# Where the edge stage of a graph network ends: order of loads, splits and norm rows before the first node tile

## The chip, the cores and the metric

The kernel runs on one core of one Trainium2 chip. The metric is the device time of one execution in microseconds. A core has five engines that run side by side, each through its own list of instructions: PE (TensorE, matmuls), DVE (VectorE), ACT (ScalarE), POOL (GpSimd) and SP (SyncE, which here only issues DMAs). They wait for one another by semaphores.

## The reference, cut to what matters

```python
x = x + gnn(layernorm(x), src, dst, edge_attr)     # 10000 nodes x 512, 2500 edges
x = x + ffn(layernorm(x))                          # 8 experts of 32, top 2, and a shared one
...
# gnn(h):
m   = relu(concat(h[src], edge_attr) @ W1.T + b1) @ W2.T + b2
agg = segment_sum(m, dst)
gi, gh = agg @ W_ih.T + b_ih, h @ W_hh.T + b_hh
r, z = sigmoid(i_r + h_r), sigmoid(i_z + h_z)
n = tanh(i_n + r * h_n)
h_new = (1 - z) * n + z * h
return h + gamma * (h_new - run_mean) * rsqrt(run_var + eps) + beta
```

## The kernel before, in words

**Two stages.** The edge stage takes the 20 tiles of 128 edges in five groups of four (`SUP = 4`), computes messages, sums those of one destination, and multiplies the sums by `W_ih` into rows of three gates (r, z, n, 512 columns each). These rows go to a table in HBM, `gates_in`. The node stage takes the 79 tiles of 128 nodes: it gathers each node's gate row from that table (`gather`, an indirect DMA that POOL issues, line 1346), adds `x @ W_hh` (scaled by the layer norm's rstd, with the mean already taken out of the weights), runs the gates, the norm and the experts, and stores the tile.

**Split products.** Every fp32 operand of a matmul is split into a high part (ACT copies it to `fp32r`: `whh_hi`, `x_hi`, `f1_hi`, `f2_hi`) and a low part (raw minus high, on DVE or POOL: `whh_lo`, `x_lo`, `f1_lo`, `f2_lo`). A product is three matmuls: hi by hi, hi by lo, lo by hi.

**The order is written by hand.** Each engine's instructions run in the order of its source. Nothing is planned at run time; an instruction that waits holds up all behind it on its engine, and a DMA that waits holds up all behind it on SP's queue. What matters here is the end of the edge stage, after the last message sums (semaphore `agg`):

- PE runs the last twelve products, three gates (q) for each of the tiles c = 16 to 19 (line 1265, 12 matmuls each), then waits for the sums of gates up to tile 18 and for all four `whh_lo` chunks (lines 1303 and 1304), and begins the node stage.
- DVE adds each product to the carried rows (`take_gates`, line 984) into `late_out` or `g_out`. Between these adds stand the four low splits of `W_hh` (`whh_lo_of`, helper line 909) and, after tile 17's adds, the two `x_low` (line 526) for the first two node tiles.
- POOL subtracts the mean from the four chunks of `W_hh` (line 782, `whh_centred`); then, as node-stage work, it makes the first tile's rstd and shift (`norm`, lines 1355 to 1361), takes the slots of tiles 0 and 1 (line 1340), waits for all twelve late stores (`late_stored`, line 1371), gathers tiles 0 and 1, and adds `bn_shift` to `x_h` (line 1390).
- ACT runs `first_norm` of tile 0 (lines 494 to 502: mean and variance), the high parts of `W_hh` chunks 0 and 1, `first_norm` of tile 1, the two `x_high` (line 520), the high parts of chunks 2 and 3 (line 788), then `first_rows` of tile 0 (lines 509 and 512). `first_norm` of tile 1 waits until POOL has made tile 0's shift.
- SP loads chunks 2 and 3 of `W_hh` (line 662), stores the twelve late gate pieces one by one (line 666, each waits for its add), then loads the experts' weights: `f1_raw` (592 KB), `f2_raw` (512 KB) and, behind a wait for the last product, `f2_last` (256 KB; lines 669 to 672). `f2_last` lies in space that the edge stage's operands hold until then.

**The node stage** is a list of periods, one for each tile (`periods`, line 464); in period t each engine does parts of several tiles. PE runs the gates r, n and half of z of tile t, a transpose, the other half of z, and the experts' products of older tiles. `b_z` is one PSUM bank: the z product of tile t+1 waits until tile t's chain on DVE (lines 1547, 1549, 1551, 1555, which use that bank) has made `x1`. That chain follows from `r_pre` (DVE, line 1589, needs the gathered row) through `r_gate` (ACT sigmoid, line 1446), `r_hn` and `n_pre` (POOL, 1398 and 1402), `n_gate` (ACT tanh, 1464) and `h_n` (POOL, 1408). In the period of tile 0 (`p.first(0)`) ACT also makes `f1_hi` and `f2_hi` (lines 1453 and 1455) and DVE runs `split_of_experts` (lines 1485 to 1493: `f1_lo`, the cast of `f2_last`, `f2_lo`, and the last row block of `f2_hi`).

Of the kernel before, what the change touches and what calls it, by code (L numbers as in the profile page):

```python
# [22 lines left out]
F32 = mybir.dt.float32  # L23
# [7 lines left out]
P = 128  # L31
# [3 lines left out]
def gnn_ffn(nc, x, src, dst, dst_rows, dst_back, attr_t, w1t, b1, w2t, b2, wih_t, whh_t, whh, x_cols, b_ih, b_hh, gamma, beta,  # L35
# [34 lines left out]
    def place(name, shape, dt=F32):  # L70
        size = 4
        for n in shape[1:]:
            size *= n

        step = ALIGN if dt == F32R else 32
        at = (cursor[0] + step - 1) // step * step
        cursor[0] = (at + size + 31) // 32 * 32
        return nc.alloc_sbuf_tensor_at(name, list(shape), dt, offset=at)
# [246 lines left out]
    rstd = {1: place("rstd1", [R, UNROLL]), 2: place("rstd2", [R, 2])}  # L325
    shift = {k: place(f"shift{k}", [R, 2]) for k in (1, 2)}
    one_rstd = place("one_rstd", [R, 2])

    late_out = [place("late_out0", [R, G3]), nc.alloc_sbuf_tensor_at("late_out1", [R, G3], F32, offset=region_msg)]
    assert cursor[0] <= region_e + 4 * (2 * K1 + 2 * DK) * SW  # L330
# [16 lines left out]
    hid_hi = place("hid_hi", [P, KF * R], F32R)  # L347
    hid_lo = place("hid_lo", [P, (KF - 1) * R], F32R)

    f2_last = nc.alloc_sbuf_tensor_at("f2_last", [P, D], F32, offset=cursor[0])  # L350
    f2_last_hi = nc.alloc_sbuf_tensor_at("f2_last_hi", [P, D], F32R, offset=cursor[0] + 4 * D)
    y = place("y", [R, 2, D])
    top = place("top", [R, 8])
# [161 lines left out]
    def x_high(act, p):  # L515

        s = p.slot(1)
        act.wait_ge(cols_in[s], 16 * (p.turn(1) + 1))
        wait_from(act, z_prod, p.t)
        act.activation(x_hi[:, s, :], x_raw[:, s, :], ACT.Copy).then_inc(x_hi_done, 1)  # L520
# [46 lines left out]
    with nc.Block() as block:  # L567
        @block.sync
        def _(sp):
# [85 lines left out]
            sp.dma_start(node_slot[:, :], slot_of_node[0:N, :].rearrange("(p t) o -> p (t o)", t=NT))\  # L655
                .then_inc(table_in, 16)


            for n in range(GS, GS + 2):
                sp.wait_ge(carried[n], 16)  # L660
            for k in range(2, DK):
                sp.dma_start(whh_raw[:, k, :], whhv[:, k, :]).then_inc(whh_in[k], 16)
            for c in range(EC - SUP, EC):
                for q in range(3):
                    sp.wait_ge(g_added, 3 * c + q + 1)
                    sp.dma_start(gates_in[R + c * R:R + (c + 1) * R, q * D:(q + 1) * D],
                                 out_of(c)[:, q * D:(q + 1) * D]).then_inc(late_stored, 16)
            sp.wait_ge(agg, EC)
            sp.dma_start(f1_raw[:, :, 0:F1], f1v).then_inc(f1_in, 16)
            sp.dma_start(f2_raw[:, :, :], f2v[:, 0:FW, :]).then_inc(f2_in, 16)  # L670
            sp.wait_ge(g_prod, 3 * EC)
            sp.dma_start(f2_last[:, :], f2v[:, FW, :]).then_inc(f2_in, 16)
            sp.wait_ge(bn_back, 16 * (2 + len(rows_of_biases)))

        @block.gpsimd
# [110 lines left out]
        def _(act):  # L786
            def hi_of(hi, raw):
                return act.activation(hi, raw, ACT.Copy)
# [103 lines left out]
                    sums_of_whh(2 * g - 3)  # L892

            act.wait_ge(iotas, 9)
            for k in range(DK):
                if k == 0:
                    first_norm(act, Period(0, -FIRST - 2))
                if k == 2:
                    first_norm(act, Period(0, -FIRST - 1))
                    for j in range(2):  # L900
                        x_high(act, Period(0, j - FIRST - 1))
                act.wait_ge(whh_centred, k + 1)
                hi_of(whh_hi[:, k, :], whh_raw[:, k, :]).then_inc(whh_hi_done, 1)
            first_rows(act, Period(0, -FIRST - 1))

        @block.vector
        def _(dve):
# [264 lines left out]
                lo_of(whh_lo[:, k, :], whh_raw[:, k, :], whh_hi[:, k, :]).then_inc(whh_lo_done, 1)  # L1172

            last = EC - SUP
            for q in range(3):
                take_gates(last, q)
            for q in range(3):
                take_gates(last + 1, q)
                if q < 2:
                    whh_lo_of(q)  # L1180
            for j in range(2):
                x_low(dve, Period(0, j - FIRST - 1))
            for q in range(3):
                take_gates(last + 2, q)
                if q > 0:
                    whh_lo_of(q + 1)
            for q in range(3):
                take_gates(last + 3, q)

        @block.tensor  # L1190
        def _(pe):
# [144 lines left out]
        def _(pool):  # L1336
# [27 lines left out]
            def body(p):  # L1364
                t = p.t
                if p.first(1):

                    pool.wait_ge(table_in, 16)
                    slots(p, 1)
                    slots(p, 2)  # L1370
                    pool.wait_ge(late_stored, 16 * 3 * SUP)
                    gather(p, 1)
                    gather(p, 2)
                    for s in range(2):
                        pool.memset(hid[:, s, HE + 3 * V:KF * P], 0.0).then_inc(hid_set, 1)
                    pool.memset(extra[:, V - 1:V], 0.5).then_inc(hid_set, 1)
                if p.has(1) and not p.early(1):
                    x_low(pool, p)
                if p.has(-1):
                    norm(p, -1, 2)  # L1380
                if p.has(-2):
                    s = p.slot(-2)
                    pool.wait_ge(extra_hi_done, t - 1)
                    pool.tensor_tensor(hid[:, s, HE + 2 * V:HE + 3 * V], extra[:, :], hid[:, s, HE:HE + V],  # L1384
                                       ALU.subtract).then_inc(extra_lo_done, 1)
                if p.has(1):
                    s = p.slot(1)
                    pool.wait_ge(x_h_done, t + 2)
                    wait_from(pool, x1_done, t)
                    pool.tensor_tensor(x_h_b[:, s, :], x_h[:, s, :], bn_shift[:, :], ALU.add).then_inc(x_h_b_done, 1)  # L1390
                if p.has(2) and not p.early(2):
                    pool.wait_ge(gates_loaded[p.slot(0)], 16 * (p.turn(0) + 1))
                    slots(p, 2)
                if p.has(0):
                    s = p.slot(0)
                    pool.wait_ge(r_done, t + 1)
                    pool.wait_ge(hn_done, t + 1)
                    pool.tensor_tensor(r_hn[:, :], r_gate[:, :], hn[:, s, :], ALU.mult).then_inc(r_hn_done, 1)  # L1398
                    wait_from(pool, n_done, t)
                    pool.wait_ge(gates_loaded[s], 16 * (p.turn(0) + 1))  # L1400
                    pool.wait_ge(r_hn_done, t + 1)
                    pool.tensor_tensor(n_pre[:, :], r_hn[:, :], gates[:, s, 2 * D:G3], ALU.add).then_inc(n_pre_done, 1)  # L1402
                if p.has(0):
                    s = p.slot(0)
                    pool.wait_ge(n_done, t + 1)
                    pool.wait_ge(h_done, t + 1)
                    wait_from(pool, z_h_n_done, t)
                    pool.tensor_tensor(h_n[:, :], h[:, s, :], n_gate[:, s, :], ALU.subtract).then_inc(h_n_done, 1)  # L1408

                if p.has(2):  # L1410
                    norm(p, 2, 1)
                    if p.has(0):
                        pool.wait_ge(n_pre_done, t + 1)
                        pool.wait_ge(r_pre_done, t + 1)
                        pool.wait_ge(z_pre_done, t + 1).then_inc(held["pool"], 1)
                    if not p.early(2):
                        gather(p, 2)
# [4 lines left out]
        def _(act):  # L1422
            def body(p):
# [23 lines left out]
                if p.has(-1):  # L1447
                    act.wait_ge(h2_turned, t)
                    wait_from(act, f1_prod, t - 1)
                    act.activation(h2_hi[:, :], b_th2[:, 0:DK * R], ACT.Copy).then_inc(h2_hi_done, 1)  # L1450
                if p.first(0):
                    act.wait_ge(f1_in, 16)
                    act.activation(f1_hi[:, :, 0:F1], f1_raw[:, :, 0:F1], ACT.Copy).then_inc(f_hi_done, 1)
                    act.wait_ge(f2_in, 32)
                    act.activation(f2_hi[:, 0:FW, :], f2_raw[:, :, :], ACT.Copy).then_inc(f_hi_done, 1)
                if p.has(-2):
                    act.wait_ge(hid_turned, t - 1)
                    wait_from(act, f2_prod, t - 2)
# [21 lines left out]

        @block.vector
        def _(dve):
            def split_of_experts(dve):
                dve.wait_ge(f_hi_done, 1)
                dve.tensor_tensor(f1_lo[:, :, 0:F1], f1_raw[:, :, 0:F1], f1_hi[:, :, 0:F1].bitcast(F32), ALU.subtract)\
                    .then_inc(f_lo_done, 1)
                dve.wait_ge(f2_in, 32)
                dve.tensor_copy(f2_last_hi[:, :], f2_last[:, :]).then_inc(f2_step, 1)
                dve.wait_ge(f_hi_done, 2)
                dve.tensor_tensor(f2_lo[:, :, :], f2_raw[:, :, :], f2_hi[:, 0:FW, :].bitcast(F32), ALU.subtract)\  # L1490
                    .then_inc(f_lo_done, 1)
                dve.wait_ge(f2_step, 6)
                dve.scalar_tensor_tensor(f2_hi[:, FW, :], f2_last_hi[:, :].bitcast(F32), is_lo[:, 1:2], f2_last[:, :],
                                         ALU.mult, ALU.add).then_inc(f_lo_done, 1)

            def products_of_n(dve, p):
                s = p.slot(1)
                dve.wait_ge(n_prod, p.t + 2)
# [12 lines left out]
            def body(p):  # L1511
# [5 lines left out]
                if p.has(0):  # L1517
# [3 lines left out]
                    dve.wait_ge(rstd_done[1], t + 1)  # L1521
                    dve.scalar_tensor_tensor(z_pre[:, :], b_z[0:R, :], rstd[1][:, p.slot4(0):p.slot4(0) + 1],
                                             gates[:, s, D:2 * D], ALU.mult, ALU.add).then_inc(z_pre_done, 1)
                if p.first(0):
                    split_of_experts(dve)
                if p.has(-2):
                    dve.wait_ge(hid_hi_done, t - 1)
                    dve.tensor_tensor(hid_lo[:, :], b_thid[:, 0:(KF - 1) * R],  # L1528
# [180 lines left out]
```

## Time and profile before

| what | value |
| --- | --- |
| median of 3 runs | 1357.15 us (1357.03 to 1357.21) |
| the profiled execution's own time | 1355.57 us |
| its span, first to last instruction | 1353.7 us |
| PE busy | 1311.4 us, 97% of the span |
| DVE, POOL, ACT busy | 938.5, 837.4, 749.4 us |
| mean granted TensorE clock | 0.99 of full speed |

The span is cut by stage: the edge stage ends near 357 us, the node stage fills the rest. PE's busy share in the page's 40 slices is 9 tenths or more from the end of the edge stage to the end but for one slice, the one from 372 us, which shows 7 tenths. PE's granted clock shows 7 tenths in the same slice. A timeline row gives the start, the duration, the engine and line, and in brackets how long the engine sat idle before it and which instruction ended that.

### The profile page before, as it was taken

The numbers are of one execution on the slowest core, as the hardware profiler recorded it, in microseconds if no ns is written. First come the engines' busy times: TensorE is split into PE (matmuls) and PEld (weight loads), VectorE is DVE, ScalarE is ACT, GpSimd is POOL, SyncE is SP. The second block draws the span as 40 slices with busy tenths as digits, with TensorE's granted clock in tenths as the row PEclk, the third lists the DMA queues.
The fourth block names the chain that finished last, engine by engine and source line by source line (L and its number), as shares of the span: only waits on it lengthen the run. The fifth ranks groups of instructions, "written<-read, shape, count | busy, mean of one in ns | idle before, by whom it ended". The sixth has DMA issues, their size and how long they took to land. (4 is left out here: it accounts for less than half of the span.)

```text
span 1353.7 us, 22871 instructions
## 1 busy us (share of the span) xinstructions
PE 1311.4 (97%) x6420; PEld 1103.4 (82%) x6420; DVE 938.5 (69%) x2117; ACT 749.4 (55%) x1744; POOL 837.4 (62%) x1121
## 2 busy tenths in 40 slices
PE   6999999999979999999999999999999999999996
PEld 5778888888758888888888888888888888888884
DVE  5576344233377778777777777778877787777775
ACT  4521323212366666666666666666666666666652
POOL 4211142203487777777777777777777777777771
PEclk9999999999979999999999999999999999999997
DMA  8223544246524334343433333343334343333420
GB/s 320 78 78 106 174 156 137 94 143 225 219 81 138 130 126 138 117 137 126 132 121 135 126 130 133 123 137 125 134 119 137 124 132 127 129 130 126 139 95 31
DMA packets 62865, 179.58 MB, mean 133 GB/s; under 512 B 9329, under 2 KB 9969, under 8 KB 62705
## 3 DMA queue, kind: packets, MB, share of 16 engines
q1 hardware_dynamic: 46912, 99.20, 21.2%
q0 software_dynamic: 15920, 79.97, 17.7%
q8 instruction: 17, 0.28, 0.1%
q14 instruction: 16, 0.12, 0.0%
HBM read 141.86 MB, written 37.29 MB: 132 GB/s over the span
## 5 line engine op out<-in xcount | busy, mean ns | idle before, releaser
L1609 PE MATMUL bank<-whh_hi,x_hi 128*128 128x512 f32 x948 | 377.3, 398 | 11.7 <-DVE x L1555 10.6
L1609 PE MATMUL bank<-whh_hi,x_lo 128*128 128x512 f32 x948 | 370.6, 391 | 0.0
L1609 PE MATMUL bank<-whh_lo,x_hi 128*128 128x512 f32 x948 | 370.2, 391 | 0.0
L1609 PEld LDWEIGHTS bank<-whh_hi,x_hi 128*128 128x128 f32 x948 | 178.6, 188 | 47.6 <-DVE x L1555 11.0
L1609 PEld LDWEIGHTS bank<-whh_hi,x_lo 128*128 128x128 f32 x948 | 178.4, 188 | 38.0
L1609 PEld LDWEIGHTS bank<-whh_lo,x_hi 128*128 128x128 f32 x948 | 178.7, 189 | 34.4
L1408 POOL TENSOR_TENSOR h_n<-h,n_gate 128x512 f32<-128x512 f32 x79 | 104.0, 1317 | 64.2 <-ACT n_gate L1464 64.2
L1355 POOL TENSOR_TENSOR rstd<-var_eps,minus_half 128x1 f32<-128x1 f32 x158 | 90.0, 570 | 65.0 <-DVE var_eps L484 64.7
L1346 POOL DMA_INDIRECT gates<-gates_in,slot_at x79 | 85.3, 1079 | 60.2 <-issue 46.2
L1402 POOL TENSOR_TENSOR n_pre<-r_hn,gates 128x512 f32<-128x512 f32 x79 | 102.7, 1300 | 13.3 <-POOL r_hn L1398 13.2
L1515 DVE TENSOR_TENSOR h_lo<-bank,h_hi 128x512 fp32r<-128x512 f32 x79 | 54.6, 692 | 79.9 <-ACT h_hi L1450 79.9
L1398 POOL TENSOR_TENSOR r_hn<-r_gate,hn 128x512 f32<-128x512 f32 x79 | 101.0, 1279 | 4.1 <-ACT r_gate L1446 2.5
L1390 POOL TENSOR_TENSOR x_h_b<-x_h,bn_shift 128x512 f32<-128x512 f32 x79 | 102.1, 1293 | 1.6 <-ACT x_h L512 1.6
L526 POOL TENSOR_TENSOR x_lo<-x_lo_raw,x_hi 128x512 fp32r<-128x512 f32 x77 | 100.7, 1308 | 2.5
L1646 PE MATMUL bank<-f_hi,h_hi 128*128 128x296 f32 x316 | 101.4, 321 | 0.8 <-DVE h_lo L1515 0.8
L1265 PE MATMUL bank<-wih_hi,a_hi 128*128 128x512 f32 x240 | 94.1, 392 | 1.8 <-DVE g_out L984 1.8
L1646 PE MATMUL bank<-f_lo,h_hi 128*128 128x296 f32 x316 | 94.8, 300 | 0.0
L1646 PE MATMUL bank<-f_hi,h_lo 128*128 128x296 f32 x316 | 94.7, 300 | 0.0
L1265 PE MATMUL bank<-wih_lo,a_hi 128*128 128x512 f32 x240 | 93.4, 389 | 0.0
L1265 PE MATMUL bank<-wih_hi,a_lo 128*128 128x512 f32 x240 | 93.4, 389 | 0.0
L1450 ACT ACTIVATE h_hi<-bank 128x512 fp32r<-128x512 f32 x79 | 47.4, 600 | 74.5 <-PE bank L531 74.4
L697 POOL DMA_INDIRECT g_out<-gates_in,carry_at x14 | 13.4, 954 | 120.0 <-DMA gates_in<-g_out 92.7
(186 smaller groups left out, 3124.8 us busy)
## 6 DMA issues: line engine op xcount, KB each, us to landing
xt<-in_x SPq DMA_DIRECT2D x79, 256.0 KB, 2.8
x_lo_raw<-in_x_cols SPq DMA_DIRECT2D x79, 256.0 KB, 2.7
out<-y SPq DMA_DIRECT2D x79, 256.0 KB, 2.0
gates_in<-g_out SPq DMA_DIRECT2D x16, 768.0 KB, 3.9
wih_lo_raw<-in_wih_t SPq DMA_DIRECT2D x4, 768.0 KB, 15.2
whh_rows<-in_whh SPq DMA_DIRECT2D x4, 768.0 KB
whh_lo_raw<-in_whh_t SPq DMA_DIRECT2D x4, 768.0 KB, 7.8
gates_in<-late_out SPq DMA_DIRECT2D x6, 256.0 KB, 7.1
```

Of the source, the lines that this page charges most:

```text
L526: eng.tensor_tensor(x_lo[:, s, :], x_raw[:, s, :], x_hi[:, s, :].bitcast(F32), ALU.subtract)\
L1265: last = pe.matmul(to[0:R, :], a[:, k, j * R:(j + 1) * R], w[:, k, q * D:(q + 1) * D], start=n == 0, stop=n == 3 * DK - 1)
L1346: pool.indirect_dma_start(out=gates[:, s, :], out_offset=None, in_=gates_in, in_offset=bass.IndirectOffsetOnAxis(ap=slot_at[:, s:s + 1], a ...
L1355: pool.tensor_tensor(rstd[which][:, of:of + 1], var_eps[which][:, :], minus_half[0:R, 0:1], ALU.pow)\
L1390: pool.tensor_tensor(x_h_b[:, s, :], x_h[:, s, :], bn_shift[:, :], ALU.add).then_inc(x_h_b_done, 1)
L1398: pool.tensor_tensor(r_hn[:, :], r_gate[:, :], hn[:, s, :], ALU.mult).then_inc(r_hn_done, 1)
L1402: pool.tensor_tensor(n_pre[:, :], r_hn[:, :], gates[:, s, 2 * D:G3], ALU.add).then_inc(n_pre_done, 1)
L1408: pool.tensor_tensor(h_n[:, :], h[:, s, :], n_gate[:, s, :], ALU.subtract).then_inc(h_n_done, 1)
L1450: act.activation(h2_hi[:, :], b_th2[:, 0:DK * R], ACT.Copy).then_inc(h2_hi_done, 1)
L1515: dve.tensor_tensor(h2_lo[:, :], b_th2[:, 0:DK * R], h2_hi[:, :].bitcast(F32), ALU.subtract)\
L1609: last = pe.matmul(to[0:R, :], a[:, s, k * R:(k + 1) * R], w[:, k, q * D:(q + 1) * D], start=n == 0, stop=n == 3 * DK - 1)
L1646: last = pe.matmul(b_f1[0:R, 0:F1], a[:, k * R:(k + 1) * R], w[:, k, 0:F1], start=n == 0, stop=n == 3 * DK - 1)
```

## The change

- The loads of `f1_raw`, `f2_raw` and `f2_last` are issued ahead of the twelve late stores; `f2_last` gets a place of its own, so it needs no wait for the last product.
- On ACT, `first_norm` of tile 0 and both `x_high` come first, then all four high parts of `W_hh`, `f1_hi`, `first_norm` of tile 1, `first_rows` of tile 0, `f2_hi`, and one new sigmoid of a 128 x 1 tile into a scratch (`warm`).
- On DVE, both `x_low` come before the adds of tile 16; `f1_lo` comes after tile 19's first add, and the rest of the experts' split after its last add. All of it leaves the period of tile 0.
- On POOL, tile 0's `x_h_b` and tile 1's `norm` come between the slots and the wait for the late stores.

```diff
+    f2_last = place("f2_last", [P, D])
+    warm = place("warm", [R, 1])
...
-    f2_last = nc.alloc_sbuf_tensor_at("f2_last", [P, D], F32, offset=cursor[0])
...
             for k in range(2, DK):
                 sp.dma_start(whh_raw[:, k, :], whhv[:, k, :]).then_inc(whh_in[k], 16)
+            sp.wait_ge(agg, EC)
+            sp.dma_start(f1_raw[:, :, 0:F1], f1v).then_inc(f1_in, 16)
+            sp.dma_start(f2_raw[:, :, :], f2v[:, 0:FW, :]).then_inc(f2_in, 16)
+            sp.dma_start(f2_last[:, :], f2v[:, FW, :]).then_inc(f2_in, 16)
             for c in range(EC - SUP, EC):
...
-            sp.wait_ge(agg, EC)
-            sp.dma_start(f1_raw[:, :, 0:F1], f1v).then_inc(f1_in, 16)
-            sp.dma_start(f2_raw[:, :, :], f2v[:, 0:FW, :]).then_inc(f2_in, 16)
-            sp.wait_ge(g_prod, 3 * EC)
-            sp.dma_start(f2_last[:, :], f2v[:, FW, :]).then_inc(f2_in, 16)
...
             act.wait_ge(iotas, 9)
+            first_norm(act, Period(0, -FIRST - 2))
+            for j in range(2):
+                x_high(act, Period(0, j - FIRST - 1))
             for k in range(DK):
-                if k == 0:
-                    first_norm(act, Period(0, -FIRST - 2))
-                if k == 2:
-                    first_norm(act, Period(0, -FIRST - 1))
-                    for j in range(2):
-                        x_high(act, Period(0, j - FIRST - 1))
                 act.wait_ge(whh_centred, k + 1)
                 hi_of(whh_hi[:, k, :], whh_raw[:, k, :]).then_inc(whh_hi_done, 1)
+            act.wait_ge(f1_in, 16)
+            act.activation(f1_hi[:, :, 0:F1], f1_raw[:, :, 0:F1], ACT.Copy).then_inc(f_hi_done, 1)
+            first_norm(act, Period(0, -FIRST - 1))
             first_rows(act, Period(0, -FIRST - 1))
+            act.wait_ge(f2_in, 32)
+            act.activation(f2_hi[:, 0:FW, :], f2_raw[:, :, :], ACT.Copy).then_inc(f_hi_done, 1)
+
+            act.activation(warm[:, :], eps_col[:, :], ACT.Sigmoid)
...
             last = EC - SUP
+            for j in range(2):
+                x_low(dve, Period(0, j - FIRST - 1))
...
-            for j in range(2):
-                x_low(dve, Period(0, j - FIRST - 1))
...
             for q in range(3):
                 take_gates(last + 3, q)
+                if q == 0:
+                    dve.wait_ge(f_hi_done, 1)
+                    dve.tensor_tensor(f1_lo[:, :, 0:F1], f1_raw[:, :, 0:F1], f1_hi[:, :, 0:F1].bitcast(F32), ALU.subtract)\
+                        .then_inc(f_lo_done, 1)
+            dve.wait_ge(f2_in, 32)
+            dve.tensor_copy(f2_last_hi[:, :], f2_last[:, :]).then_inc(f2_step, 1)
+            dve.wait_ge(f_hi_done, 2)
+            dve.tensor_tensor(f2_lo[:, :, :], f2_raw[:, :, :], f2_hi[:, 0:FW, :].bitcast(F32), ALU.subtract)\
+                .then_inc(f_lo_done, 1)
+            dve.wait_ge(f2_step, 6)
+            dve.scalar_tensor_tensor(f2_hi[:, FW, :], f2_last_hi[:, :].bitcast(F32), is_lo[:, 1:2], f2_last[:, :],
+                                     ALU.mult, ALU.add).then_inc(f_lo_done, 1)
...
                     slots(p, 2)
+                    pool.wait_ge(x_h_done, t + 2)
+                    pool.tensor_tensor(x_h_b[:, p.slot(1), :], x_h[:, p.slot(1), :], bn_shift[:, :], ALU.add)\
+                        .then_inc(x_h_b_done, 1)
+                    norm(p, 2, 1)
                     pool.wait_ge(late_stored, 16 * 3 * SUP)
...
                     pool.memset(extra[:, V - 1:V], 0.5).then_inc(hid_set, 1)
+                    return
```

The same lines leave the node stage: on ACT the block `if p.first(0)` with `f1_hi` and `f2_hi`, on DVE `split_of_experts` and its call in period 0.

## Rows read from the trace of the kernel before

**Rows 1.** Two stretches: busy time (count) of each engine, then PEclk, DMA share, GB/s.

```profile
330.00:340.00 10.00, 10.00 (x46) 8.27 (x45) 6.82 (x7) 2.98 (x2) 6.67 (x3) 1.00 0.97 345
500.00:700.00 200.00, 200.00 (x1015) 169.93 (x1014) 158.19 (x381) 134.56 (x332) 155.34 (x213) 1.00 0.39 129
```

**Rows 2.** Timeline of PE, 355 to 382 us.

```profile
355.62 0.39 PE L1265 MATMUL bank<-wih_hi,a_lo 128*128 128x512 f32 x1
...
357.07 0.50 PE L1609 MATMUL bank<-whh_hi,x_hi 128*128 128x512 f32 x1 [1.06 <-DVE whh_lo L909]
...
370.57 0.39 PE L1609 MATMUL bank<-whh_hi,x_lo 128*128 128x512 f32 x1
381.58 0.79 PE L1609 MATMUL bank<-whh_hi,x_hi 128*128 128x512 f32 x1 [10.62 <-DVE x L1555]
```

**Rows 3.** Timeline of DVE, 350 to 379 us.

```profile
350.26 1.29 DVE L526 TENSOR_TENSOR x_lo<-x_lo_raw,x_hi 128x512 fp32r<-128x512 f32 x2 [9.84 <-ACT x_hi L520]
...
356.60 1.88 DVE L984 TENSOR_TENSOR g_out<-bank,g_out 128x512 f32<-128x512 f32 x3
...
368.90 0.75 DVE L1589 SCALAR_TENSOR_TENSOR r_pre<-bank,rstd,gates 128x512 f32<-128x512 f32 x1 [5.31 <-DMA gates<-gates_in,slot_at]
...
374.41 1.48 DVE L1488 CAST f_last_hi<-f_last 128x512 fp32r<-128x512 f32 x1
...
378.65 0.68 DVE L1547 TENSOR_TENSOR bank<-bank,h_n 128x512 f32<-128x512 f32 x1
```

**Rows 4.** The last three late stores on SP's queue, line 666.

```profile
L666 SPq DMA_DIRECT2D gates_in<-g_out x3: 319/319/320, 357.3 to 358.5; - x3
...
DMA to landing us min/median/max: 2.0/2.1/2.4
```

**Rows 5.** SP's queue right behind those stores.

```profile
358.87 0.46 SPq L669 DMA_DIRECT2D f_lo_raw<-in_f1w  x1
```

**Rows 6.** Timeline of POOL, 339 to 402 us.

```profile
339.16 7.37 POOL L782 TENSOR_TENSOR whh_lo_raw<-whh_lo_raw,whh_mean 128x1536 f32<-128x1536 f32 x2 [3.33 <-DMA whh_lo_raw<-in_whh_t]
...
361.69 1.05 POOL L1346 DMA_INDIRECT gates<-gates_in,slot_at  x1 [13.97 <-DMA gates_in<-g_out]
...
364.13 1.29 POOL L1390 TENSOR_TENSOR x_h_b<-x_h,bn_shift 128x512 f32<-128x512 f32 x1
...
373.38 2.22 POOL L1402 TENSOR_TENSOR n_pre<-r_hn,gates 128x512 f32<-128x512 f32 x1
376.34 1.84 POOL L1408 TENSOR_TENSOR h_n<-h,n_gate 128x512 f32<-128x512 f32 x1 [0.74 <-ACT n_gate L1464]
...
398.81 1.29 POOL L1402 TENSOR_TENSOR n_pre<-r_hn,gates 128x512 f32<-128x512 f32 x1 [0.17 <-POOL r_hn L1398]
400.85 1.31 POOL L1408 TENSOR_TENSOR h_n<-h,n_gate 128x512 f32<-128x512 f32 x1 [0.74 <-ACT n_gate L1464]
```

**Rows 7.** The first gather of node gates (line 1346): issue to landing.

```profile
DMA to landing us min/median/max: 7.1/7.1/7.1
```

**Rows 8.** All 79 gathers of node gates (line 1346).

```profile
DMA to landing us min/median/max: 4.9/5.1/8.1
```

**Rows 9.** Timeline of ACT, 350 to 372 us.

```profile
350.65 2.85 ACT L788 ACTIVATE whh_hi<-whh_lo_raw 128x1536 fp32r<-128x1536 f32 x2
...
366.40 0.82 ACT L509 ACTIVATE h<-xt,shift,rstd 128x512 f32<-128x512 f32 x1 [11.49 <-POOL one_rstd L1361]
...
369.96 1.28 ACT L1446 ACT_TABLE_LOAD   x1
371.26 0.63 ACT L1446 ACTIVATE r_gate<-r_pre 128x512 f32<-128x512 f32 x1
```

**Rows 10.** Groups by line: ACT's table load ahead of the sigmoid.

```profile
L1446 ACT ACT_TABLE_LOAD x1 | 1.3, 1283 | 0.0
```

**Rows 11.** Two single microseconds; the clock is the column after POOL's.

```profile
373.00:374.00 1.00, 0.00 (x0) 0.00 (x0) 1.00 (x1) 0.91 (x1) 0.85 (x2) 0.61 0.00 0
386.00:387.00 1.00, 1.00 (x4) 0.79 (x3) 0.54 (x1) 0.42 (x1) 0.83 (x2) 0.56 0.00 0
```

More of the change, by code:

```diff
@@ L1450, in body @@
                     act.activation(h2_hi[:, :], b_th2[:, 0:DK * R], ACT.Copy).then_inc(h2_hi_done, 1)
[L1451 to L1455, printed above, removed]
                 if p.has(-2):
@@ L1482, in _ @@
         def _(dve):
[L1483 to L1494, printed above, removed]
             def products_of_n(dve, p):
@@ L1523, in body @@
                                              gates[:, s, D:2 * D], ALU.mult, ALU.add).then_inc(z_pre_done, 1)
-                if p.first(0):
-                    split_of_experts(dve)
                 if p.has(-2):
```

## The prediction

> **What bounds the kernel now.** I read the busy time by stretch first, then the timelines around the one hole that PE has. In the node loop PE is busy without a break, 200 us of 200, at full clock, while the other engines have room [rows 1]. So what is saved ahead of the loop arrives at the end in full. The hole is at the seam of the stages. PE ends the last edge product at 356.01 us (355.62 + 0.39), starts the node gates at 357.07 behind a low split of `W_hh`, stops at 370.96 and waits 10.62 us for tile 0's `x1` [rows 2]. The reader should follow that wait backwards, one engine at a time:
>
> - `x1` needs DVE's chain from 378.65, which began 0.47 us after its input `h_n` (376.34 + 1.84 = 378.18), since DVE was still in the experts' split [rows 3, 6].
> - `h_n` and `n_pre` took 1.84 and 2.22 us on POOL; one period later the same lines take 1.31 and 1.29 [rows 6].
> - `r_gate` began at 371.26 behind a table load, though `r_pre` was ready at 369.65 [rows 3, 9].
> - `r_pre` waited 5.31 us for the gather, which POOL issued at 361.69 after 13.97 us idle for the stores, and which took 7.1 us to land [rows 3, 6, 7].
> - The last store was issued at 358.5 and landed in 2.4 us; its add ended at 358.48, one of three that DVE ran in a row, late because both `x_low` before them had waited 9.84 us for ACT [rows 3, 4].
>
> **The change part by part.** *Late adds.* `x_low` moves ahead of tile 16's adds. It costs 1.29 us there at most [rows 3], and PE may run six products ahead of the adds (six banks), so nothing waits. The last chunk of `W_hh` is centred at 339.16 + 7.37 = 346.53 [rows 6]; its high part (2.85 / 2 = 1.43) ends at 348.0 [rows 9], and its low part, an estimate of 1.9 us from three times an `x_low`, ends by 350.4 with an add between. 60 matmuls ran from 357.07 to 370.96 [rows 2], so a product of 12 takes 2.75 us, and `f1_lo` (about 1.5, like the cast of [rows 3]) fits between tile 19's first two adds. The last add then starts 0.1 us after PE's last product and ends at 356.01 + 0.1 + 0.69 = 356.8 (an add took 1.88 / 3 = 0.63 in the row of three, some 0.69 alone) instead of 358.48 [rows 2, 3]: **1.68 us**. PE itself starts the node gates at 356.1, but has the hole ahead of it, so that microsecond alone is worth nothing.
>
> *Stores and loads.* The experts' 1360 KB are issued right behind the last `W_hh` chunks, in a stretch whose DMA is 97% busy at 345 GB/s [rows 1]: 3.9 us of transfer. If the queue keeps its order, the chunks are not later and the cost is nothing. If all share, the last chunk slips by up to 3.9 us; POOL already waits 3.33 for such a chunk [rows 6]. Even so the low part is done at 354.3, before PE wants it. Past the stores the loads no longer follow them [rows 5]: the last store lands in 2.0 us, the least of its row, not 2.4 [rows 4]: **0.4 us** (0 to 0.4).
>
> *Norm rows on POOL.* `x_h_b` and tile 1's `norm` now stand in front of the gathers and make them wait for ACT. Counted from 346.53: high part 1.43, `f1_hi` about 1.1 (its 1184 columns against 1536), a `first_norm` with a `first_rows` 3.55 (from 366.40 to the table load), then 2.27 for `x_h_b` and `norm` (364.13 to 366.40) [rows 6, 9]. That is 354.9. The stores land at 356.85 + 2.0, POOL starts 0.79 us after a landing (358.5 + 2.4 to 361.69) [rows 4, 6], so the gather goes at 359.65. Spare: 4.8 us, more than the slip of 3.9. Cost nothing.
>
> *Gather.* Before, it shared the DMA with the experts' loads, issued from 358.87 [rows 5], and landed in 7.1 us; all gathers have a median of 5.1 between 4.9 and 8.1 [rows 7, 8]. Without those loads I take 5.1, since only the second gather and one tile of x are beside it: **2.0 us** (0 to 2.2). `r_pre` then starts at 359.65 + 5.1 + 0.1 = 364.85. What else it needs is there: the rest of the split on DVE took 4.24 us beside POOL (374.41 to 378.65) [rows 3], so from 356.8 it ends by 361.1; the z product of tile 0 ends near 364.3.
>
> *Table.* `warm` asks for the sigmoid's table earlier, when ACT waits anyway. `r_gate` follows `r_pre` by 0.1 instead of 1.61 us: **1.5 us** (0 to 1.5). `f1_hi` and `f2_hi` leave a place where ACT waited for POOL next: nothing.
>
> *Split off the path.* `n_pre` 2.22 to 1.29 and `h_n` 1.84 to 1.31 [rows 6], **0.93 and 0.53** (0 to these). DVE starts its chain 0.1 after `h_n`, not 0.47: **0.37**.
>
> Sum: 1.68 + 0.4 + 2.0 + 1.5 + 0.93 + 0.53 + 0.37 = **7.4 us**. Forwards from 364.85: 0.75, 0.1, 0.63, then 1.49 to `n_pre`, 1.29, 0.74 to `h_n`, 1.31, 0.1, and 2.93 to PE's restart come to 374.2 against 381.58 [rows 2, 3, 6, 9], the same. Next late is `x1` again, for 4.2 us (PE stops at 356.1 + 13.9 = 370.0).
>
> *Clock.* PE stopped at 370.96 and its clock fell inside 373 to 374, to half (1.2 GHz); it was full again (2.4 GHz) inside 386 to 387, at 386.9 by the mean of 0.56 [rows 11], 5.3 us after the restart. The hole that is left is shorter, but the fall came early in the old one, so I leave the dip as it is, and what follows moves as a block. Without it at most half of 5.3, 2.65 us, is to be had.
>
> The span goes from 1353.7 to 1346.3 and that execution's own time from 1355.57 to 1348.2. The median of the runs is 1.58 us above that execution; the same difference kept gives 1357.15 - 7.4 = **1349.7**.
>
> One rule speaks against part of this. The Trainium skill, page "SBUF — State Buffer", section "Who interferes with whom", says that a two-port copy or cast on DVE shuts GpSimd out for the whole instruction, writing of gather descriptors included. By it the gathers could wait for the end of the split.
>
> **The rivals.**
>
> 1. *The gather stays at 7.1 us*, because the second gather, not the loads, filled its way. For: the longest landing of all, 8.1 [rows 8], is that of the second gather. Against: two other causes were there at once. Gain 5.4: 1351.7. Chance 0.14.
> 2. *The split meets the gather.* POOL's work did lengthen beside the split, by 0.93 and 0.53 [rows 6]. If POOL cannot issue before 361.1, it loses 1.45: 1351.2. Chance 0.08. The rule above is this case.
> 3. *The table load stays in front of `r_gate`*, or moves to the tanh: gain 5.9, 1351.2. Chance 0.08.
> 4. *The clock does not fall* in the shorter hole: up to 2.65 more, 1347.1 to 1349.7. Chance 0.08.
> 5. *Another wait takes the place*: `f1_hi` stands in front of `first_norm` of tile 1 on ACT, so a late `f1` load holds the norm, and by it the gather. It lands, by 1.5 MB of chunks and 0.6 MB at 345 GB/s, some 6 us after its issue near 333; to eat the gain down to 0.2% it would have to land near 357. About 1355. Chance 0.06.
> 6. *Slower*: the early sigmoid fixes a table without the tanh, and each tile switches twice. Now there is one load at this line, of 1.28 us [rows 10]. ACT is 67% busy [rows 1], of about 12 us a tile, so it could carry 2.57 more, but the load before the tanh lies between `r_pre` and `x1`. With one of the two exposed, 77 tiles cost 99 us: 1449. More than 0.1 us a tile (7.4 / 77) decides for a loss. Against: the program's present choice serves both functions in every tile. Chance 0.04. The Trainium skill, page "ScalarE activation tables: per-element evaluation and per-set limits", section "Table sets in the compiler and the runtime", says that loads are placed per block for the longest run, which would make a switch at the tanh happen once and give rival 3.
>
> **How the numbers follow.** The forecast has the remaining 0.52. 0.2%, or 2.7 us, is about what a measurement of this kernel can tell from no change. Forecast and rivals 1 to 4 are all faster by more: 0.90; rival 5 is within it: 0.06; rival 6 slower: 0.04. The range reaches up to rivals 1 and 3 together with some of the POOL terms lost, 1353.0, and down to part of rival 4, 1348.0.
>
> **What would show it.** Right: PE begins the node gates without a wait near 356.1; the three last adds lie 2.75 us apart and end near 356.8; gather issued near 359.7 and landing in about 5 us; no table load at line 1446; `n_pre` and `h_n` of tile 0 at 1.3 us; PE's hole 4 us, ended by `x1` near 374. Wrong: a POOL wait for `x_h` in front of the gather, a gather of 7 us, more than one table load after the first, or PE waits later in the loop that were not there.

## The result and the profile after

The changed kernel takes 1348.43 us in the median of 4 runs (1347.68 to 1349.72), against 1357.09 us for the kernel before (4 runs, 1356.53 to 1357.21). The ratio is 0.9938, with an interval of 0.9921 to 0.9955. It is faster by more than the 0.2% that a measurement tells from no change, and the forecast of 1349.7 and its range hold.

The profiled execution took 1349.72 us, with a span of 1347.9. From its page, the busy time of PE, then PE's busy tenths and its granted clock in 40 slices:

```profile
span 1347.9 us, 22873 instructions
...
PE 1312.0 (97%) x6420; PEld 1103.9 (82%) x6420; DVE 938.5 (70%) x2117; ACT 749.2 (56%) x1745; POOL 837.2 (62%) x1121
...
PE   6999999999989999999999999999999999999995
...
PEclk9999999999989999999999999999999999999998
```

The work of the engines is the same. The slice with the hole shows 8 tenths, where it showed 7. PE's timeline after (start, duration, engine and line; in brackets the idle time before and what ended it):

```profile
355.61 0.39 PE L1280 MATMUL bank<-wih_hi,a_lo 128*128 128x512 f32 x1
355.83 0.39 PE L1609 MATMUL bank<-whh_hi,x_hi 128*128 128x512 f32 x1
...
369.21 0.39 PE L1609 MATMUL bank<-whh_hi,x_lo 128*128 128x512 f32 x1
374.25 0.79 PE L1609 MATMUL bank<-whh_hi,x_hi 128*128 128x512 f32 x1 [4.66 <-DVE x L1555]
```

PE goes from the last edge product into the node gates without a gap, stops at 369.21 + 0.39 = 369.60, and waits 4.66 us where it waited 10.62 [rows 2]. The release is the same, tile 0's `x1`. DVE's timeline shows how it came forward:

```profile
353.31 0.69 DVE L987 TENSOR_TENSOR g_out<-bank,g_out 128x512 f32<-128x512 f32 x1 [0.66 <-PE bank L1280]
356.03 0.69 DVE L987 TENSOR_TENSOR g_out<-bank,g_out 128x512 f32<-128x512 f32 x1 [2.03 <-PE bank L1280]
356.64 0.42 DVE L1197 CAST f_last_hi<-f_last 128x512 fp32r<-128x512 f32 x1
...
364.96 0.75 DVE L1589 SCALAR_TENSOR_TENSOR r_pre<-bank,rstd,gates 128x512 f32<-128x512 f32 x1 [2.73 <-DMA gates<-gates_in,slot_at]
...
371.31 0.70 DVE L1547 TENSOR_TENSOR bank<-bank,h_n 128x512 f32<-128x512 f32 x1 [4.94 <-POOL h_n L1428]
...
373.51 0.69 DVE L1555 TENSOR_TENSOR x<-bank,x_h_b 128x512 f32<-128x512 f32 x1
```

The last adds lie 2.72 us apart and end at 356.72; `r_pre` is 3.94 us sooner than in [rows 3], and the last step of the chain (line 1555) starts at 373.51, where the kernel before has it at 380.84 (its row stands below): 7.33 us. POOL and ACT in the same stretch:

```profile
346.50 2.09 POOL L1370 TENSOR_TENSOR rstd<-var_eps,minus_half 128x1 f32<-128x1 f32 x1
348.67 1.80 POOL L1373 TENSOR_TENSOR shift<-neg_mean,rstd 128x1 f32<-128x1 f32 x1
...
354.33 1.29 POOL L1387 TENSOR_TENSOR x_h_b<-x_h,bn_shift 128x512 f32<-128x512 f32 x1 [3.47 <-ACT x_h L513]
...
359.56 1.07 POOL L1361 DMA_INDIRECT gates<-gates_in,slot_at  x1 [3.00 <-issue]
...
367.89 1.29 POOL L1422 TENSOR_TENSOR n_pre<-r_hn,gates 128x512 f32<-128x512 f32 x1
369.93 1.28 POOL L1428 TENSOR_TENSOR h_n<-h,n_gate 128x512 f32<-128x512 f32 x1 [0.74 <-ACT n_gate L1479]
```

```profile
350.71 0.64 ACT L495 ACTIVATE squares<-xt 128x512 f32<-128x512 f32 x1 [1.57 <-POOL one_rstd L1376]
...
355.22 1.28 ACT L907 ACT_TABLE_LOAD   x1
...
365.75 0.63 ACT L1466 ACTIVATE r_gate<-r_pre 128x512 f32<-128x512 f32 x1 [3.51 <-DVE r_pre L1589]
```

`n_pre` and `h_n` take 1.29 and 1.28 us instead of 2.22 and 1.84 [rows 6], the table load is gone from in front of `r_gate` [rows 9], and the gather goes 2.13 us sooner and lands in 5.3 us instead of 7.1 [rows 7]; that is the issue's row in the DMA view from 359 to 360.5:

```profile
gates<-gates_in,slot_at POOLq DMA_INDIRECT x1, 5.3
```

PE's clock still falls. Stretches, with the busy time of PE, PEld, DVE, ACT and POOL, the granted clock, the DMA share and GB/s:

```profile
373.00:374.00 1.00, 0.00 (x0) 0.00 (x0) 0.97 (x2) 1.00 (x2) 0.97 (x2) 0.72 0.00 0
374.00:380.00 6.00, 5.58 (x15) 4.09 (x16) 3.36 (x8) 3.54 (x9) 5.15 (x7) 0.50 0.39 131
380.00:381.00 1.00, 1.00 (x7) 0.90 (x6) 0.22 (x1) 0.36 (x1) 0.61 (x1) 0.87 0.00 0
```

It is at half (1.2 GHz) from about 373.4 (by the mean of 0.72) and full (2.4 GHz) again near 380.3 (0.87), 6.0 us after the restart.

**From 7.33 us to the end.** The starts of line 1555 give the rest. Tiles 0, 1 and 78 before:

```profile
380.84 0.69 DVE L1555 TENSOR_TENSOR x<-bank,x_h_b 128x512 f32<-128x512 f32 x1
...
392.71 0.69 DVE L1555 TENSOR_TENSOR x<-bank,x_h_b 128x512 f32<-128x512 f32 x1
...
1331.42 0.69 DVE L1555 TENSOR_TENSOR x<-bank,x_h_b 128x512 f32<-128x512 f32 x1
```

Tiles 1 and 78 after:

```profile
385.71 0.69 DVE L1555 TENSOR_TENSOR x<-bank,x_h_b 128x512 f32<-128x512 f32 x1
...
1325.61 0.69 DVE L1555 TENSOR_TENSOR x<-bank,x_h_b 128x512 f32<-128x512 f32 x1
```

Tile 1 follows tile 0 by 12.20 us after and by 11.87 before, which gives 0.33 back; the last tile follows tile 1 by 939.90 us (385.71 to 1325.61) where it was 938.71 (392.71 to 1331.42), which gives 1.19 back. What is left at the last tile is 5.81 us, and the spans differ by 5.8. A second profiled execution of the changed kernel (the control below) repeats 7.32 at tile 0. Its median against 19 runs of the kernel before, 1356.37 us, is 7.42 us less. The medians at the head of this section lie 8.66 us apart.

### The profile page after: what moved, and what is told of

It reads as the page before. It is cut to its first block and busy times, and to the rows that moved or that the text cites. A ratio compares the mean times of both kernels' runs of the same rounds, so it can differ in the third digit from the quotient of the medians.

```text
span 1347.9 us, 22873 instructions
## 1 busy us (share of the span) xinstructions
PE 1312.0 (97%) x6420; PEld 1103.9 (82%) x6420; DVE 938.5 (70%) x2117; ACT 749.2 (56%) x1745; POOL 837.2 (62%) x1121
```

## The experiments

All times of tile 0 are starts of the last step of its chain (380.84 before, 373.51 after); the expectations give its end, 0.69 us later. Ratios are to the kernel before, from runs on the same chip. "Norm rows" is what the change does on POOL: tile 0's `x_h_b` and tile 1's `norm` in front of the gathers.

### The warming sigmoid taken out

```diff
-            act.activation(warm[:, :], eps_col[:, :], ACT.Sigmoid)
```

> The changed kernel without the early sigmoid. Theory: the table load (1.28 us before) stands in front of r_gate again, r_gate starts 1.3 to 1.5 us later (near 367.2, not 365.75), tile 0's x1 ends near 375.6, not 374.20, and the whole is 1.4 us longer. Rival: ACT idles 3.5 us ahead of r_gate in the changed kernel, so the load runs inside that wait, x1 stays at 374.2 and the early sigmoid is worth nothing.

Measured: 1348.32 us (1347.57 to 1350.47), ratio 0.9947 [0.9931, 0.9964]; tile 0 at 373.56, 0.05 us from the changed kernel. ACT's timeline:

```profile
362.31 1.28 ACT L1465 ACT_TABLE_LOAD   x1
365.80 0.64 ACT L1465 ACTIVATE r_gate<-r_pre 128x512 f32<-128x512 f32 x1 [2.21 <-DVE r_pre L1588]
```

The rival is right. The load belongs to the sigmoid of line 1465, but it ran 3.49 us before it, in the time that ACT waited for `r_pre` anyway. With the norm rows ahead of the gathers, `warm` is worth nothing. On the kernel before it was not tried alone.

### The same once more, on another chip

> A second execution of the changed kernel without the early sigmoid. Its first trace ran the node loop at 12.20 us a tile, two traces of the changed kernel at 12.22. If that pace belongs to the program, this trace has 12.20 again; if it belongs to the execution, it may have 12.22, and then the 1.2 us over 77 tiles say nothing of the early sigmoid. Tile 0's x1 should end at 374.2 again, with the table load inside ACT's wait for r_pre; the time from it to tile 1's x1 should lie between 11.5 and 12.2, the longer the later the clock comes back.

Measured: 1349.14 us (1347.98 to 1349.33), ratio 0.9952 [0.9929, 0.9974]; tile 0 at 373.67. The load is again inside ACT's wait, at 362.28. The clock was full again near 377.6, and the last tile follows tile 1 by 938.72 us, the pace of the kernel before.

### The norm rows behind the gathers

```diff
                     slots(p, 2)
-                    pool.wait_ge(x_h_done, t + 2)
-                    pool.tensor_tensor(x_h_b[:, p.slot(1), :], x_h[:, p.slot(1), :], bn_shift[:, :], ALU.add)\
-                        .then_inc(x_h_b_done, 1)
-                    norm(p, 2, 1)
                     pool.wait_ge(late_stored, 16 * 3 * SUP)
...
                     pool.memset(extra[:, V - 1:V], 0.5).then_inc(hid_set, 1)
+                    pool.wait_ge(x_h_done, t + 2)
+                    pool.tensor_tensor(x_h_b[:, p.slot(1), :], x_h[:, p.slot(1), :], bn_shift[:, :], ALU.add)\
+                        .then_inc(x_h_b_done, 1)
+                    norm(p, 2, 1)
```

> The changed kernel with tile 0's x_h_b and tile 1's norm on POOL put back behind the two gathers. Theory: ACT can only run first_rows of tile 1 from 364.3 and first_norm of tile 2 behind it until 367.9, both in front of r_gate, so r_gate starts near 367.9, not 365.75, and x1 ends 2.1 us later, near 376.3. Rival (the prediction's own book, where this part has no price): r_gate still follows r_pre at once, x1 within 0.3 us of 374.2.

Measured: 1351.08 us (1350.9 to 1351.48), ratio 0.9965 [0.9951, 0.9979]; tile 0 at 375.40, 1.89 us later than in the changed kernel. The timelines of ACT and DVE:

```profile
364.23 0.82 ACT L510 ACTIVATE h<-xt,shift,rstd 128x512 f32<-128x512 f32 x1 [7.51 <-POOL one_rstd L1376]
...
367.69 0.62 ACT L1466 ACTIVATE r_gate<-r_pre 128x512 f32<-128x512 f32 x1
```

```profile
364.68 0.75 DVE L1589 SCALAR_TENSOR_TENSOR r_pre<-bank,rstd,gates 128x512 f32<-128x512 f32 x1 [2.48 <-DMA gates<-gates_in,slot_at]
```

`r_pre` is ready at 365.43, 0.28 us sooner than in the changed kernel, but ACT starts `first_rows` and `first_norm` only when POOL's `norm` is done, and reaches `r_gate` at 367.69. The theory is right: the norm rows are what lets the early gather count.

### The split back in the period of tile 0

```diff
-            act.wait_ge(f1_in, 16)
-            act.activation(f1_hi[:, :, 0:F1], f1_raw[:, :, 0:F1], ACT.Copy).then_inc(f_hi_done, 1)
             first_norm(act, Period(0, -FIRST - 1))
             first_rows(act, Period(0, -FIRST - 1))
-            act.wait_ge(f2_in, 32)
-            act.activation(f2_hi[:, 0:FW, :], f2_raw[:, :, :], ACT.Copy).then_inc(f_hi_done, 1)
...
+                if p.first(0):
+                    split_of_experts(dve)
```

ACT's two lines and DVE's whole split stand where they stood before the change.

> The changed kernel with the experts' split (high parts on ACT, low parts on DVE) back in the period of tile 0; the loads stay early. Theory: beside POOL the split runs long again, n_pre and h_n of tile 0 take 2.2 and 1.8 us, not 1.29 and 1.28, and DVE is free 0.5 us after h_n: x1 1.8 to 2.1 us later, near 376.2. Rival (no contention, only order): n_pre and h_n keep 1.3 us, DVE's four instructions end near 371.3, when h_n does, and x1 is within 0.3 us of 374.2.

Measured: 1350.7 us (1350.53 to 1351.09), ratio 0.996 [0.9946, 0.9974]; tile 0 at 375.31, 1.80 us later. The timelines of POOL and DVE:

```profile
367.84 2.24 POOL L1406 TENSOR_TENSOR n_pre<-r_hn,gates 128x512 f32<-128x512 f32 x1
370.82 1.82 POOL L1412 TENSOR_TENSOR h_n<-h,n_gate 128x512 f32<-128x512 f32 x1 [0.74 <-ACT n_gate L1468]
```

```profile
368.87 1.50 DVE L1492 CAST f_last_hi<-f_last 128x512 fp32r<-128x512 f32 x1
...
371.42 1.77 DVE L1497 SCALAR_TENSOR_TENSOR f_hi<-f_last_hi,is_lo,f_last 128x512 fp32r<-128x512 f32 x1
...
373.12 0.68 DVE L1551 TENSOR_TENSOR bank<-bank,h_n 128x512 f32<-128x512 f32 x1
```

The three parts of the theory are all there: both lines of POOL are as long as before, and DVE starts its chain 0.48 us after `h_n` (370.82 + 1.82). The split and POOL's work lengthen one another: alone on the changed kernel the same cast takes 0.42 us.

### The loads alone, on the kernel before

```diff
+    f2_last = place("f2_last", [P, D])
...
+            sp.wait_ge(agg, EC)
+            sp.dma_start(f1_raw[:, :, 0:F1], f1v).then_inc(f1_in, 16)
+            sp.dma_start(f2_raw[:, :, :], f2v[:, 0:FW, :]).then_inc(f2_in, 16)
+            sp.dma_start(f2_last[:, :], f2v[:, FW, :]).then_inc(f2_in, 16)
             for c in range(EC - SUP, EC):
```

The three loads leave their place behind the stores.

> The kernel before with one part of the change: the experts' loads ahead of the late stores, f2_last in a place of its own. Theory of the prediction's sum: the first gather lands in 5.1 us, not 7.1, and the last store in 2.0, not 2.4, so x1 of tile 0 ends 2.4 us earlier than 381.53, near 379.1. Rival: r_gate has a second queue in front of it, first_rows of tile 1 and first_norm of tile 2 on ACT, which ended at 369.94 when r_pre ended at 369.65; they wait for POOL's norm behind the gathers' issue, which moves by 0.4 us alone, so x1 ends 0.4 to 0.8 us earlier, near 380.9, though the gather lands 2 us sooner.

Measured: 1355.86 us (1354.88 to 1356.94), ratio 0.9999 [0.9989, 1.0008]; tile 0 at 380.74, 0.10 us sooner. The timelines of ACT and DVE:

```profile
366.30 0.82 ACT L509 ACTIVATE h<-xt,shift,rstd 128x512 f32<-128x512 f32 x1 [11.21 <-POOL one_rstd L1360]
...
369.87 1.28 ACT L1445 ACT_TABLE_LOAD   x1
371.16 0.63 ACT L1445 ACTIVATE r_gate<-r_pre 128x512 f32<-128x512 f32 x1
```

```profile
366.82 0.75 DVE L1588 SCALAR_TENSOR_TENSOR r_pre<-bank,rstd,gates 128x512 f32<-128x512 f32 x1 [3.05 <-DMA gates<-gates_in,slot_at]
```

The gather landed in 5.2 us and `r_pre` came 2.08 us sooner, so the loads did lengthen the gather. All traces agree: the first gather lands in 5.1 to 5.4 us in the nine with the loads early and in 6.1 to 7.1 in the three with the loads late. None of it reached `r_gate`, since ACT was in `first_norm` and the table load until 371.15. The rival is right.

### The norm rows alone, on the kernel before

```diff
                     slots(p, 2)
+                    pool.wait_ge(x_h_done, t + 2)
+                    pool.tensor_tensor(x_h_b[:, p.slot(1), :], x_h[:, p.slot(1), :], bn_shift[:, :], ALU.add)\
+                        .then_inc(x_h_b_done, 1)
+                    norm(p, 2, 1)
                     pool.wait_ge(late_stored, 16 * 3 * SUP)
...
                     pool.memset(extra[:, V - 1:V], 0.5).then_inc(hid_set, 1)
+                    return
```

This was run after the next experiment, whose 3.41 its expectation quotes.

> The kernel before with POOL's x_h_b of tile 0 and norm of tile 1 ahead of the gathers, and nothing else: the fourth corner beside loads alone (x1 0.10 us sooner) and both (3.41). Theory: r_pre still waits for the gather behind the loads (368.9), and first_norm of tile 2 for a tile of x that lands at 367.5 behind the same loads; r_gate starts near 370.9 in place of 371.26, x1 of tile 0 ends 0.3 to 0.5 us sooner than 381.53. Rival: the two parts add, so this one alone brings the 3.3 us that the loads alone did not.

Measured: 1354.76 us (1353.54 to 1355.55), ratio 0.999 [0.9978, 1.0002]; tile 0 at 378.95, 1.89 us sooner. Neither figure was right. ACT's timeline:

```profile
365.94 0.63 ACT L494 ACTIVATE squares<-xt 128x512 f32<-128x512 f32 x1 [5.66 <-DMA xt<-in_x]
...
368.09 1.28 ACT L1451 ACT_TABLE_LOAD   x1
369.38 0.63 ACT L1451 ACTIVATE r_gate<-r_pre 128x512 f32<-128x512 f32 x1
```

ACT no longer waits for POOL but for the next tile of x, whose transfer shares the DMA with the experts' loads. It came at 365.94, and the table load ended at 369.37; `r_pre`, with a gather of 6.1 us, was ready at 367.82 + 0.75 = 368.57. That gather is 1.0 us shorter than in the kernel before, though the edit leaves the loads where they were; why is not shown. With 7.1 us `r_pre` would have been ready near 369.6 and the gain would be about 1.5, an estimate.

### The loads and the norm rows, on the kernel before

The two diffs above together.

> The kernel before with two parts of the change: the loads early, and POOL's x_h_b of tile 0 and norm of tile 1 ahead of the gathers. Theory: the loads' 2 us were hidden only by ACT's first_rows and first_norm, which now run ahead of r_pre; with them the table load runs in ACT's wait too, so r_gate follows r_pre at 367.7 and x1 of tile 0 ends 3.5 us sooner than 381.53, near 378.0, though neither part moves it alone. Rival (the prediction's book, where the early sigmoid saves the table's 1.5 us): without it only 2.4 us are gained, 379.1.

Measured: 1352.02 us (1351.7 to 1352.75), ratio 0.997 [0.9958, 0.9982]; tile 0 at 377.43, 3.41 us sooner. ACT's timeline:

```profile
364.54 1.28 ACT L1450 ACT_TABLE_LOAD   x1
367.84 0.63 ACT L1450 ACTIVATE r_gate<-r_pre 128x512 f32<-128x512 f32 x1 [2.02 <-DVE r_pre L1593]
```

The theory is right: 0.10 us alone and 1.89 alone make 3.41 together, and the table load has gone from the path with no sigmoid to warm it.

### x's parts first, on the kernel before

```diff
             act.wait_ge(iotas, 9)
+            first_norm(act, Period(0, -FIRST - 2))
+            for j in range(2):
+                x_high(act, Period(0, j - FIRST - 1))
             for k in range(DK):
...
             last = EC - SUP
+            for j in range(2):
+                x_low(dve, Period(0, j - FIRST - 1))
```

The same lines leave the loop over `W_hh`'s chunks and the place behind tile 16's adds, and `first_norm` of tile 1 goes behind that loop.

> The kernel before with one part alone: both x_high and x_low first on ACT and DVE, first_norm of tile 1 after the high parts of the state weights. Theory: the last add ends at 356.8, not 358.48, and stores, loads, gathers, norm rows and r_gate all move with it: x1 of tile 0 ends 1.7 us sooner than 381.53, near 379.8. Rival: first_rows of tile 0 come later on ACT (it has first_norm of tile 1 behind four high parts) and hold POOL's x_h_b, so less than 0.5 us is gained.

Measured: 1354.65 us (1353.49 to 1355.15), ratio 0.9987 [0.9977, 0.9997]. The last add begins at 356.06, the gather is issued at 359.95 (before: 361.69) and tile 0 is at 379.08, 1.76 us sooner. The rows of POOL and DVE:

```profile
359.95 1.05 POOL L1344 DMA_INDIRECT gates<-gates_in,slot_at  x1 [9.04 <-DMA gates_in<-g_out]
```

```profile
379.08 0.69 DVE L1553 TENSOR_TENSOR x<-bank,x_h_b 128x512 f32<-128x512 f32 x1
```

The term of the late adds is right. It reached `r_gate` by ACT's queue: `r_pre` was ready at 366.39 + 0.75 = 367.14, and ACT came out of its table load only at 369.51, 1.74 us sooner than before.

### Control: the changed kernel as it is

> The changed kernel unaltered, as the control of this batch and as a second trace of it. Tile 0's x1 should end at 374.2 within 0.2 us again. If the 1.2 us that the first trace lost between tile 1 and tile 78 (12.220 us a tile against 12.2045 in the kernel before) belong to the program, this trace has 12.220 again; if they belong to the execution, it may show 12.20, and the whole is then some 1.5 us shorter than 1349.7.

Measured: 1348.95 us (1347.81 to 1349.28), ratio 0.9942 [0.9929, 0.9956]; tile 0 at 373.52. The clock fell near 372.5 and was full again near 379.3; tile 1 followed after 11.75 us, not 12.20. The last tile follows tile 1 by 939.89 us, as in the first execution.

### Tile 0's POOL work on DVE

POOL takes 1.3 us for each of `r_hn`, `n_pre` and `h_n`, in a row on the path, while DVE waits 4.94 us for the last.

```diff
-                if p.has(0):
+                if p.has(0) and not p.first(0):
                     s = p.slot(0)
...
+                if p.first(0):
+                    dve.wait_ge(r_done, 1)
+                    dve.wait_ge(hn_done, 1)
+                    dve.tensor_tensor(r_hn[:, :], r_gate[:, :], hn[:, s, :], ALU.mult).then_inc(r_hn_done, 1)
+                    dve.wait_ge(r_hn_done, 1)
+                    dve.tensor_tensor(n_pre[:, :], r_hn[:, :], gates[:, s, 2 * D:G3], ALU.add).then_inc(n_pre_done, 1)
+                    dve.wait_ge(n_done, 1)
+                    dve.wait_ge(h_done, 1)
+                    dve.tensor_tensor(h_n[:, :], h[:, s, :], n_gate[:, s, :], ALU.subtract).then_inc(h_n_done, 1)
```

> The changed kernel with tile 0's r_hn, n_pre and h_n on DVE, which idles 4.9 us there, instead of POOL. Theory: 512 columns take DVE about 0.65 us where POOL takes 1.29, so x1 ends 1.9 to 2.0 us sooner, near 372.3, and PE's hole is 2.7 us, not 4.66; if the clock then stays up, another 0.5 to 1 us: in all 2 to 3 us below the control. Rival: the time before h2 of tile 0 and the clock's dip take it back, and the whole is within 0.5 us of the control.

Measured: 1346.87 us (1345.65 to 1347.17), ratio 0.9929 [0.9916, 0.9943], 2.1 us under the control of the same chip. DVE takes 0.69 us for each, and tile 0 is at 371.25, 2.26 us sooner. Of that 0.28 is a gather that landed sooner in this trace (`r_pre` at 364.68, not 364.96); the other 1.98 is what the theory says. The first of DVE's three rows:

```profile
366.13 0.69 DVE L1529 TENSOR_TENSOR r_hn<-r_gate,hn 128x512 f32<-128x512 f32 x1
```

PE's timeline, then its stretch (columns as above):

```profile
371.99 0.50 PE L1618 MATMUL bank<-whh_hi,x_hi 128*128 128x512 f32 x1 [2.41 <-DVE x L1564]
...
375.08 0.66 PE L532 MATMUL bank<-ident,h 128*128 128x128 f32 x4 [1.43 <-ACT h L1461]
```

```profile
374.00:380.00 6.00, 4.79 (x27) 4.05 (x28) 2.73 (x6) 3.06 (x5) 4.99 (x6) 1.00 0.28 87
```

PE's hole is 2.41 us, and in this trace, the only one of this version, the clock stays full all the way. This version is the fastest measured. At full clock PE reaches the next thing that is late, the transposes of `h`, and waits 1.43 us for ACT.

## Why the prediction was right, and where it was not

The direction, the size and the place were right: the hole's 10.62 us became 4.66, with `x1` still behind it, near 374 as forecast. By its terms, where an experiment isolates them (tile 0's chain, us):

| step of the prediction | forecast | measured | by |
| --- | --- | --- | --- |
| late adds | 1.68 | 1.76 | x's parts first alone |
| stores, gather, table together | 0.4 + 2.0 + 1.5 = 3.9 | 3.41 | loads and norm rows |
| of that: loads alone | 2.4 | 0.10 | loads alone |
| of that: norm rows alone | 0 | 1.89 | norm rows alone |
| of that: `warm` | 1.5 | 0 (0.05) | sigmoid taken out |
| split off the path | 0.93 + 0.53 + 0.37 = 1.83 | 1.80 | split back in the period |
| sum | 7.4 | 6.97; the whole change 7.33 | |

Of the 3.41 us, 1.42 come only with both parts together. The three measured terms leave 0.36 us of the 7.33 to no single experiment.

**The step that failed: "Cost nothing", of the norm rows on POOL.** The price was right, since POOL was done at 356.56 and issued the gather at 359.56, 0.09 us from the forecast. But the prediction asked only what the step costs, not what waits for it. ACT waited for the `norm` of tile 1, and behind that stood `first_rows`, `first_norm`, the table load and `r_gate` in one queue. In the kernel before, `r_gate` had two inputs that were late together: `r_pre` was ready at 369.65 [rows 3], and ACT was free for the table load at 369.96 [rows 9]. With the table load behind it, ACT's side was the later by far: 371.24. The prediction read it as a table load only. So it gave 2.4 us to the loads (2.0 by the gather, 0.4 by the stores), which by themselves gained 0.10, and 1.5 to the warming sigmoid, which gained nothing where the norm rows already stand ahead. As a length the gather's term was right: 7.1 us became 5.3. That the sum held is in part luck: the change happened to do both halves at once, and had it left out the norm rows, the same forecast would have been some 1.9 us too good, as the run with these rows behind the gathers shows.

**The spare on POOL** was 359.56 - 356.56 = 3.0 us, not 4.8. Tile 0's `norm` took 2.09 and 1.80 us on its first two lines; in the kernel before, where DVE stood idle beside them (its 9.84 us wait in [rows 3]), they took 0.58 and 0.19. The first line before on POOL, then what DVE ran beside it after:

```profile
346.49 0.58 POOL L1355 TENSOR_TENSOR rstd<-var_eps,minus_half 128x1 f32<-128x1 f32 x1
```

```profile
345.76 2.39 DVE L912 TENSOR_TENSOR whh_lo<-whh_lo_raw,whh_hi 128x1536 fp32r<-128x1536 f32 x1
```

Each long one ends within 0.5 us of one of DVE's two low parts of `W_hh` (345.76 to 348.15 and 348.68 to 350.42). All twelve traces divide the same way: 2.1 and 1.8 us in the eight with the low parts beside them, 0.58 and 0.19 in the four without. The Trainium skill, page "SBUF — State Buffer", section "Who interferes with whom", says that a DVE instruction with two inputs in SBUF contends with a GpSimd instruction that reads SBUF, and these rows agree. What the prediction feared by the same page, that the split shuts POOL out from writing the gather's descriptors, was not put to the test here: the split ended at 358.86, before the gather.

**The rivals.** The gather (1) fell to 5.3 us, and the loads are shown to do it. The split (2) met no gather. The table (3) stayed nowhere, though for another reason than forecast. The clock (4) did fall in the changed kernel; in the one trace with tile 0 on DVE it did not. So the rival can happen with a hole of 2.41 us, but one trace does not show that it always does: with x's parts first the clock fell 1.96 us after PE stopped. Its price, up to 2.65 us, was too high: tile 1 follows tile 0 by 11.49 us where the clock stays full and by 11.87 in the kernel before, a difference of 0.38. `f1_hi` (5) ended at 349.14 and held nobody. The switch per tile (6) did not come: the trace has two loads in all, at lines 787 and 907. The Trainium skill, page "ScalarE activation tables: per-element evaluation and per-set limits", section "Table sets in the compiler and the runtime", has loads placed per block for the longest run; the prediction read from it a second load at the tanh, and the trace has it at `warm`, with the tanh served by the same one.

**From the chain to the median.** The forecast kept 7.4 us as a block. In the profiled executions 1.5 of 7.33 did not arrive: 0.33 between tiles 0 and 1, and 1.19 by the pace of the loop. The first goes with the clock: tile 1's step is 11.49 us with tile 0 on DVE, where the clock stays full; of the four traces whose PE restarts near 374.3 it is 11.50 or 11.51 where the clock is full again by 377.6, 11.75 by 379.3, 12.20 by 380.3. The second has two levels and no part of the change that it follows: from tile 1 to the last, six profiled executions took 938.7 to 938.8 us (the kernel before, the sigmoid taken out twice, the loads alone, the loads with the norm rows, tile 0 on DVE) and six took 939.9 (the changed kernel twice, the other four). The runs of the changed kernel also fall in two groups, 1347.7 to 1347.9 and 1349.0 to 1349.7, the two profiled ones in the higher. That one program has both groups speaks for the execution, but no untraced run shows its loop, so it stays open. The forecast carried 7.4 us from one profiled execution to a median; spans 5.8 apart and medians 7.42 and 8.66 apart lie on both sides of that, so part of its closeness at the end is luck too.

## What to carry to other kernels

Before a late input is priced, list everything that its consumer waits for, its own engine's queue among it, with the time at which each is ready: making the one that is ready first come sooner is worth nothing (0.10 us here), making the one that is ready last come sooner is worth about its distance to the next (1.6 us by the rows, 1.89 in the run), and both together are worth more than the sum (3.41). A step that moves needs two questions, what it costs and who is released by it; "costs nothing" answers only the first. And a short hole ahead of a loop can be shortened by lending one tile's work to an engine that sits idle in it.

## What the hardware showed

- A table load does not wait for its instruction's inputs: it ran at 362.31, 3.49 us ahead of its sigmoid at 365.80. It cost time only where ACT came late to the instruction; 366.30 to 371.15 in the loads-alone run is such a case.
- With the same 128x512 operation on two fp32 tiles, DVE takes 0.69 us and POOL 1.29.
- PE's clock stayed at 2.4 GHz through a hole of 2.41 us (one trace) and fell to 1.2 GHz in each one of 4.60 us or more, 2.0 to 5.0 us after PE stopped. In the four traces that restart within 0.2 us of each other it fell near 372.5, 373.4, 374.1 and 374.1 and was full again near 379.3, 380.3, 377.5 and 377.6. So the dips lasted 6.8, 6.8, 3.4 and 3.4 us, and the two later falls gave the two short dips; what sets the two lengths is not shown.
